# First unit's norm ahead of the weight folds and the key zeroing; two TensorE steps behind the second score group

**Profile.** One profiled execution on the slowest core, in us unless ns is written; L12 is line 12 of the kernel. 1 busy time (PEld: TensorE's weight loads), 2 busy tenths in 40 slices (PEclk: granted clock), 3 DMA queues, 4 the chain that ended last, 5 costly groups with the idle time before them and its releaser, 6 DMA issues. The chain is left out here.

```text
span 2511.4 us, 62944 instructions
## 1 busy us (share of the span) xinstructions
PE 2088.3 (83%) x17788; PEld 1333.2 (53%) x17788; DVE 1738.7 (69%) x5213; ACT 1456.9 (58%) x3386; POOL 1066.9 (42%) x1223
## 2 busy tenths in 40 slices
PE   3899999898999974999949999998889999479940
PEld 1445555554555544999923555555555555267730
DVE  4877777777777743555538788888888886345567
ACT  1466666666666661777723566666666666356644
POOL 3112344443444345777751113333333331556655
PEclk9999999999999995999967999999999999689975
DMA  6332233332223216222233343334333340423345
GB/s 193 77 80 66 74 89 91 93 98 75 75 75 83 72 32 151 67 68 67 69 106 86 98 103 98 103 102 122 106 92 100 103 113 21 126 82 90 90 138 174
DMA packets 215147, 235.21 MB, mean 94 GB/s; under 512 B 30652, under 2 KB 194812, under 8 KB 206556
## 3 DMA queue, kind: packets, MB, share of 16 engines
q1 hardware_dynamic: 193980, 195.59, 29.6%
q0 software_dynamic: 17088, 35.29, 4.7%
q10 hardware_dynamic: 3824, 1.17, 0.2%
HBM read 129.29 MB, written 105.03 MB: 93 GB/s over the span
## 5 line engine op out<-in xcount | busy, mean ns | idle before, releaser
L513 DVE TENSOR_REDUCE neg_max<-m_ps 128x1 f32<-128x384 f32 (+3 forms) x1408 | 863.2, 638 | 246.2 <-PE m_ps L234 233.4
L397 ACT ACTIVATE probs<-s_ps 128x1024 f32<-128x1024 f32 (+3 forms) x1024 | 693.6, 702 | 422.4 <-PE s_ps L196 409.0
L234 PE MATMUL m_ps<-k_stack,q_stack 128*128 128x128 bf16 (+3 forms) x2048 | 517.7, 307 | 0.0
L196 PE MATMUL s_ps<-q_stack,k_stack 128*128 128x512 bf16 (+3 forms) x2048 | 505.6, 302 | 0.0
L194 PE MATMUL s_ps<-ident_sb,causal_sb 128*128 128x128 bf16 x2048 | 410.7, 221 | 31.5 <-ACT probs L397 20.5
L229 PE MATMUL m_ps<-causal_sb,ident_sb 128*128 128x128 bf16 (+2 forms) x1408 | 353.6, 251 | 88.9 <-DVE neg_max L513 73.3
L212 PE MATMUL o_ps<-probs,v_aug 128*32 128x512 f32 (+3 forms) x4096 | 382.4, 445 | 0.0
L1540 POOL DMA_INDIRECT token_out<-x_out,x_ids x278 | 297.1, 1069 | 151.6 <-issue 85.3
L1272 POOL DMA_INDIRECT sorted_in<-route_rows,route_row x256 | 257.2, 1005 | 212.5 <-DVE route_row L1114 140.5
L1474 ACT ACTIVATE x_hidden<-s_ps,x_tile 128x128 f32<-128x128 f32 x828 | 242.8, 366 | 118.3 <-PE s_ps L1441 81.4
L229 PEld LDWEIGHTS m_ps<-causal_sb,ident_sb 128*128 128x128 bf16 x1408 | 137.8, 98 | 241.0 <-DVE neg_max L513 213.9
(11 more groups left out here) (211 smaller groups left out, 2829.2 us busy)
## 6 DMA issues: line engine op xcount, KB each, us to landing
q_stack<-stack_dram SPq DMA_DIRECT2D x64, 512.0 KB
k_stack<-stack_dram SPq DMA_DIRECT2D x64, 512.0 KB
stack_dram<-part SPq DMA_DIRECT2D x64, 384.0 KB
x_rows<-sorted_in SPq DMA_DIRECT2D x278, 65.0 KB
stack_dram<-part SPq DMA_DIRECT2D x64, 256.0 KB
stack_dram<-part SPq DMA_DIRECT2D x64, 128.0 KB
route_shared<-token_out SPq DMA_DIRECT2D x16, 512.0 KB, 4.0
last_got_sb<-token_out SPq DMA_DIRECT2D x16, 512.0 KB, 4.2
```

Source lines behind the costliest of these rows:

```text
L196: last = mm(bank[:, 0:T - kt * P], A.k_stack[:, cur, half, pair, kt * P:(kt + 1) * P], A.q_stack[:, cur, pair, kt * P:T], start=False, sto ...
L234: last = mm(bank[:, h - h0, :], A.q_stack[:, nxt, pair, qt * P:(qt + 1) * P], A.k_stack[:, nxt, half, pair, 0:keys], start=False, stop=(h ...
L397: do(A.probs[:, g % 4, :, 0:T - kt * P], W.s_ps[:, 2 * (g % 2):2 * (g % 2) + 2, 0:T - kt * P], ACT.Exp, scale=SCALE).then_inc(A.probs_read ...
L513: v.tensor_reduce(A.neg_max[:, ph, qt, h0:h0 + heads], W.m_ps[:, g % 2, 0:heads * (qt + 1) * P].rearrange("p (h k) -> p h k", h=heads), AX ...
```

**Starting point.**

| what | value |
|---|---|
| median of three runs | 2517.74 us |
| the profiled execution: its time, its span | 2513.14 us, 2511.4 us |
| busy: TensorE, VectorE, ScalarE, GpSimd | 2088.3, 1738.7, 1456.9, 1066.9 us |
| VectorE's max reductions of scores (L513) | 1408, mean 638 ns |
| from one unit to the next in layer 0, by `mixed` (L1017) between 319.6 and 867.0 us | 10 steps in 547.4 us |
| TensorE idle, 300 to 900 us, just before the transposes of heads (L303) | 10.9 us |
| the same before the mixing product (L1184) | 8.2 us |
| the same before the output projection (L313) | 0.0 us |
| start of ScalarE's first table load, its length | 25.43 us, 1.28 us |
| DMA share of 16 engines: 22 to 26, 26 to 30, 30 to 34 us | 1.11, 0.73, 0.00 |

**Task.**

```python
# x: (16, 512, 128) f32; 16 heads of 8; ln(x) = (x - mean) / sqrt(var + 1e-5)
x = x + ln(attn0(ln(x)))     # latent keys and values, gelu, biases
x = x + ln(ffn0(ln(x)))      # below
x = x + ln(attn1(ln(x)))     # alibi bias
x = x + ln(ffn1(ln(x)))      # router, top 2 of 14 experts, gelu

def attn0(x):
    q = x @ Wq + bq
    g = gelu(x @ Wkd + bkd)
    kv = (g[..., :32] + g[..., 32:]) @ Wku + bku        # k, v
    s = where(causal, q @ k.T / sqrt(8), -inf)          # per head
    return (softmax(s) @ v) @ Wo + bo

def ffn0(x):
    n = layer_norm(x, g1, be1)
    x = x + n + (n @ mix_w + mix_b)
    n = layer_norm(x, g2, be2)
    probs = softmax(n @ router_w)                       # top 2 of 8 experts
    return x + combine(top2(probs), experts_silu(n))
```

**Change tried.** Six edits, of which the first four act before the first scores:

- VectorE zeroes one half of the key stack at the start and goes straight into step -2. The other half, the token tables and the fold come in slot 2 of step -2, behind the first unit's norm; TensorE's fold products come in the same slot, behind the transposes of the normed unit.
- TensorE waits for the folds before step 0, and GpSimd no longer waits for the loads or the folds.
- ScalarE runs a one-column Gelu before its first step.
- The constant of -0.5 that GpSimd uses is set by a memset instead of a load.
- In every step of both layers, `finish_turned` (slot 5, the transposes of heads) and `route_mix` (slot 8, layer 0, the mixing product) are issued behind `scores(slot, 1)` instead of ahead of it.
- VectorE's `mixed` (slot 8), which reads the mixing product, comes behind all of the slot's max reductions, where it came behind the first. Slot 8 has three of them.

```diff
--- before.py
+++ after.py
@@ -314,6 +314,8 @@
             last.then_inc(A.y_full, 1)
             return A.y_ready, now
 
+        if layer == 0 and isinstance(n, int) and n == 0:
+            pe.wait_ge(W.folded, 1)
         for slot in range(SLOTS):
             groups = schedule[slot] if near and has(n + 1) else []
             if has(n):
@@ -323,13 +325,13 @@
             if slot == 6 and has(n - 2) and layer == 0:
                 misc_is_free()
                 free = route_turn_n(pe, nc, R, W, n - 2)
+            if has(n):
+                scores(slot, 1)
             if slot == 8 and has(n - 2) and layer == 0:
                 misc_is_free()
                 free = route_mix(pe, nc, R, W, n - 2)
             if slot == 5 and has(n - 1):
                 free = finish_turned()
-            if has(n):
-                scores(slot, 1)
             for ph, g in groups[1:2]:
                 max_group(ph, g)
             if slot % TT == 1:
@@ -348,6 +350,8 @@
                 free = heads_turned(3, now - 1)
             if slot == 2 and ahead and has(n + 2):
                 free = project_x()
+            if slot == 2 and layer == 0 and isinstance(n, int) and n == -2:
+                fold_tensor(pe, nc, W)
             if slot == 3 and ahead and has(n + 2) and layer == 0:
                 free = project_latent()
             if slot == 4 and ahead and has(n + 2):
@@ -368,7 +372,7 @@
             if slot == 0 and layer == 0 and isinstance(n, int) and n == B + 2:
                 fold_experts_tensor(pe, nc, A, R, X, W, 1)
             if slot == 11 and isinstance(n, int) and n == -2:
-                pe.wait_ge(A.v_set, 2 * layer + 2)
+                pe.wait_ge(A.v_set, 2 * layer + 3)
             if slot == 11 and ahead and has(n + 2):
                 free = project_v()
             if slot == 12 and has(n - 2):
@@ -572,10 +576,10 @@
             groups = schedule[slot] if near and has(n + 1) else []
             for ph, g in groups[:1]:
                 take_max(ph, g)
+            for ph, g in groups[1:]:
+                take_max(ph, g)
             if slot == 8 and has(n - 2) and layer == 0:
                 route.mixed(n - 2)
-            for ph, g in groups[1:]:
-                take_max(ph, g)
             if slot == 14 and has(n - 2):
                 route.logits(n - 2)
             if slot == 1 and has(n - 1):
@@ -596,6 +600,12 @@
                 if begun(now + 2):
                     dve.wait_ge(A.xnt_full, now + 2)
                 normalise(A.xn, x_in)
+            if slot == 2 and layer == 0 and isinstance(n, int) and n == -2:
+                zero_keys(nc, A, 1)
+                dve.wait_ge(*W.all_loaded)
+                route_rows_vector(dve, nc, W)
+                fold_vector(dve, nc, W)
+                dve.wait_ge(W.folded, 1)
             if slot in (6, 8) and ahead and has(n + 2):
                 which = 0 if slot == 6 else 1
                 dve.wait_ge(A.rest_ready, 2 * (now + 2) + which + 1)
@@ -647,18 +657,18 @@
     sweep(dve, body, -2 if layer == 0 else -3)
 
 
-def zero_keys(dve, nc, A):
-
-
-    nc.vector.memset(A.k_stack[64:P, :, 0, :, :].bitcast(F32), 0.0)
-    nc.vector.memset(A.k_stack[0:64, :, 1, :, :].bitcast(F32), 0.0).then_inc(A.rows_set, 1)
+def zero_keys(nc, A, half):
+
+
+    rows = slice(64 - 64 * half, P - 64 * half)
+    nc.vector.memset(A.k_stack[rows, :, half, :, :].bitcast(F32), 0.0).then_inc(A.rows_set, 1)
 
 
 def set_values(pool, nc, A, layer):
 
 
     nc.gpsimd.memset(A.v_aug[:, :, :, :, :], 0.0).then_inc(A.v_set, 1)
-    pool.wait_ge(A.v_set, 2 * layer + 1)
+    pool.wait_ge(A.v_set, 2 * layer + 2)
     nc.gpsimd.memset(A.v_aug[:, :, :, :, D:D + 1], 1.0).then_inc(A.v_set, 1)
 
 
@@ -825,7 +835,7 @@
                 sp.wait_ge(A.scores_full, GROUPS * now)
                 sp.sem_inc(W.passed, 1)
             if isinstance(n, int) and n == -2:
-                sp.wait_ge(A.rows_set, 1)
+                sp.wait_ge(A.rows_set, 2)
                 sp.wait_ge(A.rows_written, 16 * NB * (layer + 2))
                 sp.sem_inc(W.passed, 1)
             for half in range(2):
@@ -1907,8 +1917,9 @@
         x_sb = sb(ctx, "x", [P, TILES, C])
         (W.ident, W.ident16, W.causal, W.before, W.ones16, W.ones32) = (constant(name, consts[name]) for name in
             "ident ident16 causal before ones16 ones32".split())
-        (W.upto, W.partition, W.numbers, W.regions, W.minus_half) = (constant(name, consts[name]) for name in
-            "upto partition numbers regions minus_half".split())
+        (W.upto, W.partition, W.numbers, W.regions) = (constant(name, consts[name]) for name in
+            "upto partition numbers regions".split())
+        W.minus_half, W.warm = sb(ctx, "minus_half", [P, 8]), sb(ctx, "warm", [64, 1])
         W.zeros, W.spare = sb(ctx, "zeros", [P, C]), sb(ctx, "spare", [P, MAX_E, 2])
         W.token, W.token_first = sb(ctx, "token", [P, TILES]), sb(ctx, "token_first", [P, 3])
         W.wq = [constant(f"wq{i}", weights[f"wq{i}"]) for i in range(2)]
@@ -1976,7 +1987,7 @@
             else:
                 eng.wait_ge(x_rest, 16)
 
-        W.wait_for_x = wait_for_x
+        W.wait_for_x, W.all_loaded = wait_for_x, all_loaded
         x_view = x.rearrange("b (t p) c -> p (b t) c", p=P)
         out_view = out.rearrange("b (t p) c -> p (b t) c", p=P)
         block = ctx.enter_context(nc.Block())
@@ -2010,8 +2021,6 @@
         @block.tensor
         def _(pe):
             pe.wait_ge(*all_loaded)
-            fold_tensor(pe, nc, W)
-            pe.wait_ge(W.folded, 1)
             for layer in range(2):
                 attention_tensor(pe, nc, A, W, R[layer], X[layer])
                 table_tensor(pe, nc, R[layer], W)
@@ -2025,6 +2034,7 @@
             for tile, ap in loads[1::2]:
                 act.dma_start(tile[:], ap).then_inc(constants_loaded, 16)
             act.wait_ge(*all_loaded)
+            nc.scalar.activation(W.warm[:, :], W.bkd[:, :], ACT.Gelu)
             for layer in range(2):
                 attention_scalar(act, nc, A, W, R[layer])
                 table_pads(act, nc, R[layer], W, 1)
@@ -2034,11 +2044,7 @@
 
         @block.vector
         def _(dve):
-            zero_keys(dve, nc, A)
-            dve.wait_ge(*all_loaded)
-            route_rows_vector(dve, nc, W)
-            fold_vector(dve, nc, W)
-            dve.wait_ge(W.folded, 1)
+            zero_keys(nc, A, 0)
             R[1].kept = bufs["kept"]
             for layer in range(2):
                 if layer == 1:
@@ -2055,9 +2061,9 @@
 
         @block.gpsimd
         def _(pool):
+            nc.gpsimd.memset(W.minus_half[:, :], -0.5).then_inc(A.v_set, 1)
             set_values(pool, nc, A, 0)
-            pool.wait_ge(*all_loaded)
-            pool.wait_ge(W.folded, 1)
+            pool.wait_ge(A.v_set, 3)
             for layer in range(2):
                 if layer == 1:
                     experts_done(pool, R[0], X[0])
```

**Effect.** New time over old: 1.0063, so slower.

The changed kernel took 2533.01 us (median of 8 runs, 2527.11 to 2538.75) beside 2517.84 us of the kernel before on the same chip: ratio 1.0063, 95% interval 1.0048 to 1.0077. It is slower by 15 us, where 2513 us was forecast. The profiled execution took 2528.55 us.

What follows compares the result with a forecast made beforehand. Three effects of similar size were taken to act, one against the other two: -10.7 (start), -6.6 and -5 (slot 5, layers 0 and 1), +18 (slot 8), summing to -4, or 2513 us; range 2502 to 2524.

Steps and rivals of the forecast that it cites:

- the start: Before the first scores: first unit's transposes start near 14.2 us instead of 24.25, first max group about 10.7 earlier: -10.7 us.
- the transposes of heads: Slot 5: score group fills TensorE's misc bank wait, 0.44 us a step; -6.6 in layer 0, perhaps -5 in layer 1.
- slot 8: Layer 0: mixing product's reader comes behind two more max reductions, output projection shifts by 1.4 us; thirteen steps, +18 us.
- the pipeline hangs on it: Start of the kernel: the first max group's lead of about 10.7 us was counted in full, -10.7.
- ScalarE's table load: Start of the kernel: the early Gelu takes this 1.28 us load from behind the first unit's transposes.

**Why the prediction was wrong.**

**The main cause.** The change made the kernel slower because TensorE lost 1.5 us in each of thirteen steps of layer 0: VectorE's reader of the mixing product had been put behind all three max reductions of its slot. The output projection needs the PSUM bank that this reader frees, so TensorE stood 1.82 us ahead of it, where it had not stood before, and VectorE's next step waited for that projection. With the reader alone put back behind the first reduction, and everything else of the change kept, the kernel took 2501.80 us, 0.995 of before, where the changed kernel is 1.0063; with the two edits of slot 8 alone it took 2539.36 us, 26 us more than the 2513.45 beside it. Behind one, two and three reductions the step took 53.8, 54.75 and 55.5 us.

**The sum, term by term.** The forecast was a gain of 4 us, and it failed in the size of its terms. Forecast was -10.7 for the start, -11.6 for the transposes of heads, +18 for slot 8, together -4 us. Measured apart they are -2.8 (2510.66 for 2513.45), -8.7 (2501.95 for 2510.66) and +26, together +14, and the whole change gave +15. The start's own effect is not clear of noise (ratio 0.9994, 0.9984 to 1.0003), though it is without the added Gelu (0.9982, 0.9973 to 0.9992); the other two terms had the right sign. All three sizes missed the same way, by 8, 3 and 8 us, so that nothing cancelled.

- *Slot 8, +18 forecast.* The mechanism was foreseen: product in its old place, two reductions, reader, projection 1.4 us late in thirteen steps. The step grew by 1.5 us with slot 8 alone, close to that; thirteen such steps are 20 us. What was left out is what the wait does to TensorE's clock: with slot 8 alone some 4 us of the 26 are in four steps in which it fell. The last 2 us are not traced to one place. After some of the 1.82 us standstills the granted clock fell from full speed (2.4 GHz) to 0.50 (1.2 GHz) for about 3 us (261 to 264 us in one step of the changed kernel), and that step took 0.8 us more, 56.4 for 55.5. The Trainium skill, "TensorE: Matmul & The Clock Gate", section "What's actually happening", says that a hardware block sets the array's clock by how busy the array has been of late; this trace agrees, in that the falls come in steps with the 1.82 us standstill, but only in some of them. With the reader back in its place the same part of the step stayed at 1.00.
- *The start, -10.7 forecast.* This step missed by as much, 8 us: the head start was real, but "the pipeline hangs on it" did not hold to the end. The first max group came 9.3 us earlier. Of the 10.7 forecast (its parts, 10.05, 1.28 and -0.4, add up to 10.9) the 1.28 us for ScalarE's table load never arrived: with and without the early Gelu the first max group comes 33.3 us after the first transposes, because the time saved goes into a longer wait for the key stack from DRAM (3.88 us for 2.15). With the start's edits alone the kernel was 9.5 us ahead at the first transposes of heads, 7.3 at layer 0's last, 10.5 at layer 1's first and 5.2 at layer 1's last, and 2.8 in the median of the whole (4.7 without the Gelu). In layer 1, 4.2 us went in the two steps in which the loop returns to its top, where the profile names nothing that TensorE waits for: 3.94 and 3.88 us for 2.36 and 2.74 before. All six kernels with the earlier start wait 3.5 to 4.0 us there, the two without it 2.4 to 2.7. Leaving out ScalarE's added Gelu left the waits at 3.77 and 3.54 us. The Trainium skill, "Runtime: NRT & Kernel Launch", section "Instruction fetch mechanics", says that a taken branch to code that is no longer held makes the engine fetch it by DMA before it goes on. The traces agree: at each of these waits they show a 16 KB transfer on an instruction queue, though not which engine it serves. The waits of 2.4 to 3.0 us have one, the waits of 3.5 to 4.0 us have two, and the later one ends 1.6 to 2.2 us into the wait where the single one ends after 0.7 to 1.4. Why there are two of them in layer 1 of the kernels with the changed start stays open: those edits move TensorE's instructions as well as its times, and no run parts the two. So does where the last 2 to 3 us went, in the last expert stage.
- *The transposes of heads, -11.6 forecast.* In layer 0 the 0.44 us a step was right, 54.4 to 54.0 us, but 13 steps have the wait and not 15: 5.7 us for 6.6. In layer 1 about 5 us were put down without looking for the wait. In the trace of before only the weight loads of these transposes wait in layer 1, 4.8 us in 13 places in all, 0.37 each, and the products show no wait of their own. Though all of it went, an ordinary step there fell by only 0.3 us (51.35 to 51.08); the layer's stage went from 737.8 to 735.5 us, 2.3 for the 5. Together that is 8 us, near the 8.7 measured: the term was too large by 3 us, most of it in layer 1. The profiled executions do not split it so cleanly, since they also differ in falls of the clock in layer 0 (stage 779.9 to 771.1 us) and in the expert stage between the layers (487.6 and 491.8 us).

**What the edits are worth apart.** The product behind the score group is harmless: 53.8 us a step with it, 54.0 without, and 2501.80 and 2501.95 us in all. These two kernels, neither of which has the reader's move, are the fastest of those measured, 12 us under before.

**What to carry to other kernels.**

When two engines share a buffer, put its reader directly behind its writer in the reading engine's order, and ask of every instruction moved behind others who waits for the buffer it frees: here two reductions of 0.64 us ahead of a reader cost both engines 1.5 us a step. A single edit that moves both sides of such a pair mixes a gain and a loss, so time each side alone. A head start is worth what is left of it at the end: follow it stage by stage before counting it.

**What was not expected of the hardware.**

- After a standstill of 1.82 us in an otherwise full stream TensorE's granted clock fell to 0.50 for about 3 us, in some steps and not in others; a step with such a fall took 0.8 to about 1.3 us more. Leaving aside the steps in which the loop returns and the last two of layer 0, the kernel with slot 8 alone has four such steps and the changed kernel two. The six kernels in which TensorE stands still there for 1.03 us or not at all have none.
- TensorE's wait on returning to the loop's top is not fixed: in layer 1 it was 2.4 to 2.7 us in two kernels and 3.5 to 4.0 in six whose loop code is nearly the same, and such a step took up to 2.4 us more (56.3 for 53.9). The longer waits have two 16 KB transfers on an instruction queue where the shorter have one.
